# Depthwise convolution as banded matmuls: strips of weights stored by unit and column, bands read in pieces of 4256 bytes

**Profile.** The page is one execution under the profiler, slowest core; times in us unless marked ns, Lnnn a source line. Parts: engine busy times, 40 slices in busy tenths (PEclk is TensorE's granted clock), DMA queues, the critical chain, the costliest instruction groups (busy, mean ns, idle before and its releaser), DMA issues.

```text
span 191.8 us, 3965 instructions; the slowest of 8 cores (187.0 to 191.8 us)
## 1 busy us (share of the span) xinstructions
PE 148.3 (77%) x1585; PEld 117.2 (61%) x1585; DVE 143.1 (75%) x312; ACT 120.1 (63%) x203; POOL 57.7 (30%) x84
## 2 busy tenths in 40 slices
PE   0029928799999899979989999997689999992000
PEld 0028727699999899979966766743346566561000
DVE  6672997246675557687969989899599998716993
ACT  3003796264448869993985989888799888333100
POOL 8900297799400000003039593000000000000940
PEclk9999957699999999999999999999999999999555
DMA  4991999989999999700000000000000000000446
GB/s 122 238 176 36 195 170 166 222 183 200 213 221 203 213 214 199 169 3 3 2 0 3 0 0 0 3 2 0 0 0 3 0 0 3 2 0 0 139 160 193
DMA packets 16504, 17.53 MB, mean 91 GB/s; under 512 B 2377, under 2 KB 14793, under 8 KB 16486
## 3 DMA queue, kind: packets, MB, share of 16 engines
q1 hardware_dynamic: 15030, 16.90, 41.4%
q10 hardware_dynamic: 1456, 0.38, 1.1%
HBM read 14.58 MB, written 2.70 MB: 90 GB/s over the span
## 4 chain that ended last, share of the span: by engine, by line
PE 53%; DVE 19%; ACT 11%; DMA 10%; issue 2%; DVEq 2%; SPq 1%; POOL 1%
PE psum L915 13%; PE psum L1038 11%; PE psum L1072 11%; DMA area<-x 6%; PE psum L1076 6%; DMA area<-kz_d 4%; PE psum L932 3%; DVE ST L580 3%; ACT XT L492 3%; DVE xn_words L865 3%; DVE XT L862 2%; PE psum L903 2%; PE psum L875 2%; DVE am L755 2%; DVEq L77 2%
## 5 line engine op out<-in xcount | busy, mean ns | idle before, releaser
L915 PE MATMUL psum<-XT,area 128*128 128x96 f16 x672 | 41.4, 219 | 2.0 <-DVE XT L635 1.3
L915 PEld LDWEIGHTS psum<-XT,area 128*128 128x128 f16 x672 | 40.1, 142 | 2.5 <-issue 1.5
L635 DVE TENSOR_TENSOR XT<-psum,XT 64x384 f16<-64x384 f32 x24 | 13.4, 558 | 21.1 <-ACT XT L413 20.7
L361 POOL TENSOR_TENSOR xn_words<-area,XT 64x512 f32<-64x512 f32 x3 | 7.4, 2492 | 60.5 <-ACT area L540 60.5
L483 ACT ACTIVATE area<-psum,b1s 128x768 f32<-128x768 f32 x24 | 21.6, 900 | 5.1 <-PE psum L1038 4.2
L755 DVE TENSOR_REDUCE am<-area 128x1 f32<-128x1536 f32 (+2 forms) x14 | 20.9, 1512 | 1.2 <-ACT area L483 1.2
L520 ACT ACTIVATE area<-area,gm 128x768 f32<-128x768 f32 x24 | 20.4, 924 | 1.4 <-DVE gm L802 1.4
L413 ACT ACTIVATE XT<-psum 64x384 f16<-64x384 f32 x24 | 12.0, 498 | 12.0 <-PE psum L903 11.6
L353 POOL TENSOR_SCALAR xn_words<-X,VR,SM 96x192 f32<-96x192 f32 x26 | 15.5, 702 | 10.2 <-DVE SM L733 10.2
L875 PE MATMUL psum<-identf,area 128*96 128x128 f32 x32 | 7.3, 365 | 13.3 <-DMA area<-x 13.3
L421 ACT ACTIVATE CO<-psum 128x384 f32<-128x384 f32 x24 | 11.6, 493 | 7.2 <-PE psum L915 6.8
(11 more groups left out here) (155 smaller groups left out, 328.6 us busy)
## 6 DMA issues: line engine op xcount, KB each, us to landing
area<-kz_d SPq DMA_DIRECT2D x48, 224.0 KB, 5.3
area<-x SPq DMA_DIRECT2D x3, 512.0 KB, 7.7
out<-XT SPq DMA_DIRECT2D x2, 512.0 KB, 2.6
area<-x SPq DMA_DIRECT2D x3, 256.0 KB, 11.0
out<-xn_words SPq DMA_DIRECT2D x3, 256.0 KB, 2.9
area<-w SPq DMA_DIRECT2D x1, 540.0 KB
area<-w SPq DMA_DIRECT2D x1, 480.0 KB
out<-XT SPq DMA_DIRECT2D x1, 384.0 KB, 2.4
```

Of the source, the lines that this page charges most:

```text
L635: v.tensor_tensor(out=halves(k, pair, 1), in0=turned4(pair), in1=halves(k, pair, 0), op=ALU.subtract) \
L915: last = t.matmul(o, BAND[k % SLOTS][:, 2 * g + pair, :, a], XT[:, k * UG + g, pair, :, a:a + H], start=(a == 0), stop=(a == KS - 1))
```

**Old kernel.**

- time, median of 2: 194.94 us
- the profiled execution's own time / its span: 193.72 us / 191.8 us (core 7, the slowest; cores 187.0 to 191.8)
- busy share of the span: TensorE 77%, weight loads 61%, VectorE 75%, ScalarE 63%, GpSimd 30%
- convolution's matmuls and weight loads: 672 each, 41.4 and 40.1 us busy
- DMA: 17.53 MB in 16504 packets, of which 14793 are under 2 KB
- bands: 48 transfers of 224 KB, 5.3 us median from issue to landing

**Computes.**

```python
w_sym = (weight + rot90(weight, 1) + rot90(weight, 2) + rot90(weight, 3)) * 0.25
x = x + dwconv(ln_c(x), w_sym)          # 192 channels, 32x32, 7x7, padding 3
t = to_tokens(x)
t = t + bitlinear(gelu(bitlinear(ln_t(t), W1, b1)), W2, b2)   # 192 -> 768 -> 192
out = from_tokens(t)
# bitlinear: signs of the weights by group, then one scale from the group's largest output
```

**Change tried.** A row of `kz_d` is now one unit and one half of the channels of a group of four, and within it the columns of the strip come first, with the words of all eight (group, part) pairs of a column next to each other (112 words, 224 bytes). So the part of the strip that a partition needs lies in one piece: 19 columns of 224 bytes, 4256 bytes, against 8 pieces of 896 bytes before. Only columns that can hold nonzero words are read, for each half of the image's columns separately, in 8 transfers for a unit instead of 4; the rest of a slot keeps the zeros of its first memset. The zeros of the strips are stored from a slot that has been cleared, ahead of the taps, and the buffer `KQ` holds the taps alone. In the band matrix in SBUF the 128 columns of a weight load lie 56 words (112 bytes) apart, where they lay 7 words (14 bytes) apart. The taps are now prepared on 24 partitions in place of 96.

```diff
-TW = 2 * W - 1
-STRIP = TW * KROW
-BANDW = W * KROW
+QROW = UC // PC * KROW
+WIN = W // 2 + PAD
+SKIP = W // 2 - PAD
+TLEN = W // 2 + WIN + PAD - 1
+TAP = KOFF - SKIP
+ZT = TLEN - TAP - KS
+LOADS = 2 * CG
...
-        kz_d = nc.dram_tensor("kz_d", (C, STRIP), F16).ap()
+        kz_d = nc.dram_tensor("kz_d", (PC * NU, TLEN * QROW), F16).ap()
...
-        BAND = [f.bitcast(F16).rearrange("p (q m a) -> p q m a", q=2 * UG, a=KS) for f in BANDF]
+        BAND = [f.bitcast(F16).rearrange("p (m q a) -> p q m a", q=2 * UG, a=KS) for f in BANDF]
...
-        KQ = sb("KQ", [C // 2, 2, TW, 2, KS], F16)
+        KQ = sb("KQ", [PC * NU, KS, 2, UC // PC, KS], F16)
...
-        def band_source(k, c):
-
-            return bass.AP(tensor=kz_d.tensor, offset=(k * UC + c) * STRIP,
-                           ap=[[KROW, W], [PC * STRIP, 2 * UG], [1, BANDW]])
+        def band_source(k, c, half):
+
+            return bass.AP(tensor=kz_d.tensor, offset=((c * NU + k) * TLEN + half * PAD) * QROW,
+                           ap=[[QROW, W // 2], [1, WIN * QROW]])
...
-            sp.wait_ge(st_ker, 16)
+            sp.wait_ge(st_ker, 48)
...
-                    dst = BANDF[k % SLOTS][i * W:(i + 1) * W].bitcast(F16).rearrange("p (q c n) -> p q c n", q=2 * UG, c=PC)
-                    sp.dma_start(dst[:, :, c, :], band_source(k, c)).then_inc(ld_band[k % SLOTS], 16)
+                    for half in range(2):
+                        c = i % PC
+                        first = (c * W + (0 if half else SKIP)) * QROW
+                        dst = BANDF[k % SLOTS][i * W + half * WH:i * W + (half + 1) * WH].bitcast(F16)[:, first:first + WIN * QROW]
+                        sp.dma_start(dst, band_source(k, c, half)).then_inc(ld_band[k % SLOTS], 16)
...
-            pool.memset(KQ[:, :, :, :, :], 0.0).then_inc(kq_zero, 1)
...
-            act.dma_start(kraw[:, :, :, :], cw.rearrange("(p s) o a b -> p s (o a) b", s=2)).then_inc(ld_k, 16)
+            for c in range(PC):
+                act.dma_start(kraw[c * NU:(c + 1) * NU].rearrange("p q a b -> p q (a b)"),
+                              cw.rearrange("(k q s) o a b -> s k q (o a b)", s=PC, k=NU)[c]).then_inc(ld_k, 16)
+            act.wait_ge(blank[1], 1)
+            for t0 in (0, TAP + KS):
+                act.dma_start(kz_d[:, t0 * QROW:(t0 + ZT) * QROW], BANDF[1][0:PC * NU].bitcast(F16)[:, 0:ZT * QROW]).then_inc(st_ker, 16)
...
-            act.dma_start(kz_d.rearrange("(p s) n -> p (s n)", s=2), KQ[:, :, :, :, :].rearrange("p s t l a -> p (s t l a)")) \
+            act.dma_start(kz_d[:, TAP * QROW:(TAP + KS) * QROW], KQ[:, :, :, :, :].rearrange("p t l q a -> p (t l q a)")) \
                 .then_inc(st_ker, 16)
...
             for k in (1, 2, 3):
-                for s in range(2):
-                    v.tensor_tensor(out=kacc[:, s, :, :], in0=(kraw if k == 1 else kacc)[:, s, :, :], in1=rot(s, k),
-                                    op=ALU.add).then_inc(ker_step, 1)
-                n += 2
-                dve.wait_ge(ker_step, n)
+                v.tensor_tensor(out=kacc[:, :, :, :], in0=(kraw if k == 1 else kacc)[:, :, :, :], in1=rot(k),
+                                op=ALU.add).then_inc(ker_step, 1)
+                dve.wait_ge(ker_step, k)
...
-                pe.wait_ge(ld_band[k % SLOTS], 16 * CG * (k // SLOTS + 1))
+                pe.wait_ge(ld_band[k % SLOTS], 16 * LOADS * (k // SLOTS + 1))
```

More of the change, by code:

```diff
@@ L91, in build @@
         OUTU = xn_words[0:C1, 0:B * PIX].rearrange("p (b h w) -> p b h w", b=B, h=H)
-        BW = UG * CG * BANDW // 2
+        BW = PC * W * QROW // 2
         AREA = SLOTS * BW + 2 * B * PIX + GROUPS * (3 * C + HID)
@@ L138, in build @@
         ones = sb("ones", [P, P])
-        kraw = sb("kraw", [C // 2, 2, KS, KS])
-        kacc = sb("kacc", [C // 2, 2, KS, KS])
-        KQ = sb("KQ", [C // 2, 2, TW, 2, KS], F16)
+        kraw = sb("kraw", [PC * NU, UC // PC, KS, KS])
+        kacc = sb("kacc", [PC * NU, UC // PC, KS, KS])
+        KQ = sb("KQ", [PC * NU, KS, 2, UC // PC, KS], F16)
         b1s = sb("b1s", [P, MT])
@@ L259, in _ @@
                 for i in range(CG):
-                    c = i % PC
-                    dst = BANDF[k % SLOTS][i * W:(i + 1) * W].bitcast(F16).rearrange("p (q c n) -> p q c n", q=2 * UG, c=PC)
-                    sp.dma_start(dst[:, :, c, :], band_source(k, c)).then_inc(ld_band[k % SLOTS], 16)
+                    for half in range(2):
[3 more added lines that the diff above has]
+                        sp.dma_start(dst, band_source(k, c, half)).then_inc(ld_band[k % SLOTS], 16)
                 if k == 0:
@@ L375, in _ @@
             act.dma_start(gains[:, :], gain).then_inc(ld_b, 16)
-            act.wait_ge(ker_step, 9)
-            act.dma_start(kz_d.rearrange("(p s) n -> p (s n)", s=2), KQ[:, :, :, :, :].rearrange("p s t l a -> p (s t l a)")) \
+            act.wait_ge(ker_step, 6)
+            act.dma_start(kz_d[:, TAP * QROW:(TAP + KS) * QROW], KQ[:, :, :, :, :].rearrange("p t l q a -> p (t l q a)")) \
                 .then_inc(st_ker, 16)
@@ L546, in _, with rot @@
             v.memset(BANDF[1], 0.0).then_inc(blank[1], 1)
-            dve.wait_ge(ld_k, 16)
+            dve.wait_ge(ld_k, 32)
             rev = slice(None, None, -1)
-            def rot(s, k):
-                w = kraw[:, s, :, :]
+            def rot(k):
+                w = kraw[:, :, :, :]
                 if k == 1:
-                    return w[:, :, rev].rearrange("p a b -> p b a")
+                    return w[:, :, :, rev].rearrange("p q a b -> p q b a")
                 if k == 2:
-                    return w[:, rev, rev]
-                return w[:, rev, :].rearrange("p a b -> p b a")
-            n = 0
+                    return w[:, :, rev, rev]
+                return w[:, :, rev, :].rearrange("p q a b -> p q b a")
             for k in (1, 2, 3):
-                for s in range(2):
-                    v.tensor_tensor(out=kacc[:, s, :, :], in0=(kraw if k == 1 else kacc)[:, s, :, :], in1=rot(s, k),
-                                    op=ALU.add).then_inc(ker_step, 1)
-                n += 2
-                dve.wait_ge(ker_step, n)
-            v.tensor_scalar(kacc[:, :, :, :], kacc[:, :, :, :], 0.25 * KSC, None, ALU.mult).then_inc(ker_step, 1)
[L566 to L572, removed]
+                v.tensor_tensor(out=kacc[:, :, :, :], in0=(kraw if k == 1 else kacc)[:, :, :, :], in1=rot(k),
+                                op=ALU.add).then_inc(ker_step, 1)
+                dve.wait_ge(ker_step, k)
+            v.tensor_scalar(kacc[:, :, :, :], kacc[:, :, :, :], 0.25 * KSC, None, ALU.mult).then_inc(ker_step, 1)
+            dve.wait_ge(ker_step, 4)
+            kt = kacc[:, :, :, :].rearrange("p q a j -> p j q a")
+            v.tensor_copy(KQ[:, :, 0, :, :], kt).then_inc(ker_step, 1)
+            dve.wait_ge(ker_step, 5)
+            v.tensor_tensor(out=KQ[:, :, 1, :, :], in0=kt, in1=KQ[:, :, 0, :, :], op=ALU.subtract).then_inc(ker_step, 1)
             v.memset(BANDF[2], 0.0).then_inc(blank[2], 1)
```

**Outcome.** The kernel now needs 4.4% more time.

The changed kernel takes 202.2 us (median of 12 runs) against 194.05 us for the kernel before (10 runs on the same chip): a ratio of 1.044, interval 1.039 to 1.048, about 8 us more. Some executions of any of these kernels, whatever the edit, fall in a slower state in which one die has a lower clock: medians here take in every run, ratios leave those out. The profiled execution's slowest core has a span of 200.7 us.

A forecast was written before the change was run, and what follows sets the result against it. The prediction took TensorE as the limit in the convolution stage, with band transfers almost all hidden. From 194.9 us it subtracted 0.6 for the band wait and 0.3 at the start, giving 194.0 us, range 190.8 to 198.5.

The forecast's parts named there:

- The stride of the weights: Convolution's weight loads: columns going from 14 to 112 bytes apart were expected to keep the pace of 53 ns.
- The rival that the prediction named: Convolution: loads at 112 bytes take twice as long, 53 to 106 ns per pair, about 230 us; some such slowing 0.18.
- the milder form: Convolution: weight loads slow by less than double; it made up most of the 0.18 given to some such slowing.
- no longer dense: Convolution's weight loads: a 14-byte stride is already no dense read, so 112 bytes should hold 53 ns.
- The row that the prediction leaned on: Profile row: loads from x, 128 bytes between float32 words, 182 ns for 96 columns against the convolution's 142 for 128.
- The landing of the taps: Kernel start: the prediction named only longer vector operations on the taps, and gave them no time in its sum.
- off the path: Tap preparation: small vector operations become longer on 24 partitions instead of 96, with no time added to the forecast.
- their wait of 0.6 us: Convolution stage: TensorE's total wait for bands, the most that cutting a unit's bands from 917 to 545 KB could return.
- The gain forecast at the load of x: Kernel start: smaller store of strips shortens TensorE's 13.3 us wait for x, at most 0.5 us, counted as 0.3.

**Why the forecast of no change was wrong.**

The prediction was 194.0 us, no change; the kernel takes 202.2 us. Two costs of about 4 us each made it slower, and each of them was in the prediction as something that costs nothing.

**The stride of the weights: the step that failed first.** The prediction said that 14 bytes is no dense read already, so that the pace of 53 ns for a pair of weight load and matmul would hold at 112 bytes. It rose to 60.2 ns: the convolution's 672 pairs went from 41.4 to 46.0 us busy, and from the first to the last matmul of the convolution 58.9 us pass instead of 55.2 (medians of the cores). With only the view of the slot put back to 14 bytes, in a kernel that keeps all of the new transfers, 42 matmuls took 2.23 us again and the kernel 198.84 us. The rival that the prediction named, a slower load, was thus the right mechanism; its price of 106 ns for a pair (36 us in all) was much too high for what happened, and the milder form got too small a chance. Across four strides in otherwise equal kernels a pair took 44 ns (2 bytes), 53 ns (14 bytes), 61 ns (28 bytes) and 60 ns (112 bytes). So 14 bytes already cost something, but not all: the prediction took "no longer dense" as a yes or no where the runs show degrees, and from 28 bytes on nothing more was added. The Trainium skill, SBUF - State Buffer, section Specifications, says that SBUF has lines of 16 bytes and that each step to a new line pays a penalty. By that page 128 words 14 bytes apart touch about 112 lines, and 128 lines at 16 bytes or more; 53.1 ns times 128/112 is an estimate of 60.7 ns, and the traces agree with 60.2 ns at 112 bytes and 61 ns at 28. At 2 bytes the same proportion does not hold: 16 lines would make an estimate of 8 ns, and 44.3 were measured. That the stride sets the pace is thus shown; that it does so by counting lines is argued from two ratios.

The row that the prediction leaned on could not have told. It saw 182 ns for loads of x with 128 bytes between words and put that down to queueing behind slow matmuls. That row is 184 ns after the change, and it never showed a pace: those loads hide behind float32 matmuls, 16 of which take 3.62 us, 226 ns each.

**The landing of the taps: the step that failed second.** The prediction called the preparation of the taps on 24 partitions "off the path". The operations themselves do take no longer in sum (4.2 us against 4.1). But to spread the taps by unit and column their load became 192 pieces of 196 bytes in two transfers, where it was 96 pieces of 392 bytes in one, and they land at 12.9 us instead of 6.2. VectorE works in order: taps, clearing of a slot, statistics of x. On the slowest core that chain had ended 3.8 us before x needed it; a delay of 6.7 us used that up and put the statistics at 20.8 us instead of 17.9. In the median of the cores the convolution begins at 38.0 us instead of 33.1. With the taps read in 24 pieces and nothing else changed they landed at 5.5 to 7.1 us, the convolution began at 32.5 us, and the kernel took 198.43 us. So the way the load is cut is the cause, not the vector operations and not ScalarE's new wait for zeros. The number of pieces alone is not the measure: 24 pieces land no earlier than the 96 before (4.6 to 6.4 us over the cores). Both of these loads have one piece for a partition, the late one has eight; no run separates that from the size of the pieces.

The traces have a record of every piece, and they show that the taps wait more than they move. On the slowest core the 192 pieces take 16 ns each in the median, but the first starts at 4.8 us and the last at 11.4 us, and 414 pieces of x start in between; before, the 96 pieces start between 2.9 and 5.4 us. So about 2 of the 6.7 us are lost before the first piece and most of the rest between pieces. That they wait for pieces of x is argued, not shown: the DMA engines were 77% busy from 0 to 10 us, but 72% before the change too. The Trainium skill, DMA: Bandwidth & Descriptors, section Queues, rings and completion order, says that a DMA engine takes its queues in turn, packet by packet. By that rule a load of many pieces takes turns with x on every engine that it uses; no run here shows whose turn it was.

**What was right.** The transfers of bands were indeed hidden: their wait of 0.6 us is gone and the DMA moves 26% fewer bytes (12.93 for 17.53 MB), and that is worth nothing measurable. With both edits, stride and taps, the kernel took 195.71 us beside 195.02 us before, a ratio of 0.998 (0.992 to 1.004). The gain forecast at the load of x, 0.3 us, cannot be seen: the first transposes of x begin at 10.8 us after and 10.9 us before in the median of the cores, and in the changed kernel the path at the start does not run through x.

The sum: 4.9 us later at the start and 3.7 us longer in the convolution make 8.7 us in the medians of the cores (from unrounded starts), against 8.2 us measured.

**What to carry to other kernels.**

A layout serves two readers: when a transfer is made contiguous by moving a stride into the weight loads, the saved DMA time counts only if something waits for it, while the stride is paid in every load that sets TensorE's pace. Price such a stride by measured steps (here 2, 14 and 28 bytes differ, 28 and 112 do not), not by whether it is "dense". And ask of every small transfer at the start how much slack the engine behind it has, in its program order: taps of 38 KB set the start of the whole kernel here.

**What the runs showed of the hardware beyond that.**

Even the old layout paid for its stride: with the 128 columns of a load 2 bytes apart, the pair of load and matmul took 44.3 ns instead of 53.1. And then issuing becomes the limit: SyncE spends about 0.46 us from one of its small transfers to the next, 8 of them for a unit make 3.7 us, as long as TensorE then needs for a unit (56 matmuls at 44.3 ns, 0.88 and 0.35 us of transposes), and TensorE waited 2.4 us for bands although the DMA engines were only 47 to 50% busy (50 to 70 us).

The stride cost nothing while TensorE's granted clock was low. The convolution's first 28 pairs, on cores where it was 0.50 to 0.51 (1.2 GHz), took 2.40 us at 2 bytes, 2.42 at 14 and 2.43 at 112; where it was 1.00 (2.4 GHz) they took 1.60, 1.82 and 1.98 us. So at the low clock the load did not set the pace of a pair.

Issue time goes by how a load is cut, too. The two transfers of taps took ScalarE's queue 2.26 us with eight pieces for a partition (192 in all) and 0.94 us with one (24 in all). The number alone does not set it: the one transfer of 96 pieces before the change, one for a partition, took 0.41 us.
